# Two moves in TensorE's order of work in a fused sampling, attention and expert kernel

## What was changed

On TensorE `sample_kv` moves from behind the output and a `side` piece to directly behind the first `up`. The second `up` moves directly behind the first `down`, so that the `side` piece between them comes behind the second `up`, ahead of another `side` piece. On ScalarE the copy of that piece moves from ahead of the two ReLUs of the second half to behind them. ScalarE's other copies, that of keys and values too, keep their places.

```diff
 # TensorE, body
                     if not first:
                         up(i - 1, g, 0)
+                    if not last:
+                        sample_kv(i, g)
                     next(attn, None)
                     if g:
                         if not first:
...
                     next(side, None)
-                    if not last:
-                        sample_kv(i, g)
                     next(attn, None)
                     if gated:
                         inputs_T(i * S2 + (g + 1 - S2), 0)
                     next(attn, None)
                     if not first:
                         down(i - 1, g, 0)
-                    if g < TILES:
-                        next(side, None)
                     if not first:
                         up(i - 1, g, 1)
                     next(attn, None)
+                    if g < TILES:
+                        next(side, None)
                     next(side, None)
                     if gated:
                         inputs_T(i * S2 + (g + 1 - S2), 1)
 # ScalarE, body
                     next(fin, None)
                     next(attn, None)
-                    if g < TILES:
-                        next(side, None)
                     if not first:
                         relu(i - 1, g, 1, 0)
                         relu(i - 1, g, 1, 1)
                     next(attn, None)
+                    if g < TILES:
+                        next(side, None)
                     next(side, None)
```

## The program it belongs to

```python
# 1: 8 sample points for each of 1024 queries, bilinear, then keys and values
sampled = bilinear_sample(feature_map, sampling_points)
keys   = jnp.einsum('bnpc,dc->bnpd', sampled, W_k)
values = jnp.einsum('bnpc,dc->bnpd', sampled, W_v)
...
out = jnp.einsum('bnhp,bnphd->bnhd', attn, v).reshape(B, Nq, C)
# 2: linear attention over the 1024 queries
h = h + _L0_attn_ref(_layernorm(h, axis=-1), ...)
# 3: 16 experts, two of them weighted by the gate, all computed
h = jax.nn.relu(jnp.einsum('bsh,ehf->bsef', x, w1) + b1)
expert_out = jnp.einsum('bsef,efh->bseh', h, w2) + b2
```

## The kernel as it stood

| | |
|---|---|
| median of 3 runs | 4117.75 us |
| profiled execution, its own time | 4111.35 us |
| its span in the trace | 4109.5 us |
| TensorE busy (matmuls) | 3525.2 us, 86% of the span |
| VectorE busy | 2893.4 us, 70% |
| ScalarE busy | 2172.4 us, 53% |
| GpSimd busy | 2174.6 us, 53% |
| mean granted TensorE clock | 0.927 of full speed |
| chain of waits, share by engine | TensorE 55%, VectorE 26%, "issue" 8%, ScalarE 7% |

### Its profile

One profiled execution on the slowest core, in us unless ns is written; L12 is line 12 of the kernel. 1 busy time (PEld: TensorE's weight loads), 2 busy tenths in 40 slices (PEclk: granted clock), 3 DMA queues, 4 the chain that ended last, 5 costly groups with the idle time before them and its releaser, 6 DMA issues.

```text
span 4109.5 us, 99630 instructions
## 1 busy us (share of the span) xinstructions
PE 3525.2 (86%) x37600; PEld 3014.5 (73%) x37600; DVE 2893.4 (70%) x5239; ACT 2172.4 (53%) x4849; POOL 2174.6 (53%) x2052
## 2 busy tenths in 40 slices
PE   3567989889898989989898998989989898998887
PEld 2456778778777877778787777878777787777766
DVE  0267786867777686777778677676867768677763
ACT  1234556555555655555565555546555465555554
POOL 0477655555555455565545555554555555556500
PEclk9978999999999999999899999989999999999999
DMA  6775748375573836547384664837456383742200
GB/s 200 232 257 171 225 126 254 108 218 167 158 218 107 258 116 200 185 141 234 98 250 133 193 200 128 244 97 243 141 176 211 115 260 95 226 138 85 76 4 6
DMA packets 680772, 687.81 MB, mean 167 GB/s; under 512 B 75530, under 2 KB 598078, under 8 KB 663742
## 3 DMA queue, kind: packets, MB, share of 16 engines
q1 hardware_dynamic: 581950, 412.22, 32.9%
q0 software_dynamic: 98304, 268.57, 21.1%
HBM read 405.90 MB, written 274.73 MB: 166 GB/s over the span
## 4 chain that ended last, share of the span: by engine, by line
PE 55%; DVE 26%; issue 8%; ACT 7%; POOL 2%; DMA 1%; SPq 1%; DVEq 0%; ACTq 0%; POOLq 0%
PE st L453 10%; PE yb L612 10%; PE hb L597 7%; DVE kv_sb L1056 6%; DVE wbuf L1056 5%; PE xa L385 4%; PE kv L468 4%; PE cb L510 3%; PE xa L407 3%; ACT hid L920 3%; POOL gath L359 2%; PE st L385 2%; PE cb L385 2%; PE cb L497 2%; PE cb L564 2%
## 5 line engine op out<-in xcount | busy, mean ns | idle before, releaser
L359 POOL DMA_INDIRECT gath<-corner_map,idx x2048 | 2174.4, 1062 | 1717.4 <-DVE wbuf L1056 805.2
L1056 DVE TENSOR_TENSOR wbuf<-gath,w 128x1024 f32<-128x1024 f32 x512 | 612.1, 1219 | 232.7 <-PE st L453 159.6
L920 ACT ACTIVATE hid<-hb 128x512 f32<-128x512 f32 x1024 | 555.4, 595 | 305.9 <-PE hb L597 288.4
L612 PE MATMUL yb<-hid,w 128*64 128x128 f32 x8192 | 616.4, 297 | 113.0 <-ACT hid L920 93.4
L612 PEld LDWEIGHTS yb<-hid,w 128*64 128x64 f32 x8192 | 483.9, 147 | 212.8 <-ACT hid L920 135.4
L453 PE MATMUL st<-id_sb,wbuf 128*128 128x128 f32 x4096 | 570.1, 299 | 68.4 <-issue 37.4
L597 PE MATMUL hb<-xgT,w 64*128 64x128 f32 x8192 | 616.5, 288 | 0.0
L597 PEld LDWEIGHTS hb<-xgT,w 64*128 64x128 f32 x8192 | 518.0, 190 | 104.0 <-issue 99.8
L453 PEld LDWEIGHTS st<-id_sb,wbuf 128*128 128x128 f32 x4096 | 511.8, 155 | 99.9 <-issue 74.1
L385 PE MATMUL xa<-id_sb,img 128*128 128x128 f32 x2048 | 354.2, 300 | 124.0 <-ACT rows L711 72.6
L711 ACT ACTIVATE sampT<-st 128x512 f32<-128x512 f32 x256 | 152.6, 596 | 552.7 <-PE st L453 550.4
(11 more groups left out here) (185 smaller groups left out, 4430.1 us busy)
## 6 DMA issues: line engine op xcount, KB each, us to landing
corner_map<-rows SPq DMA_DIRECT2D x224, 1024.0 KB
img<-x_dram SPq DMA_DIRECT2D x128, 1024.0 KB
gath<-corner_map,idx POOLq DMA_INDIRECT x2048
corner_map<-rows SPq DMA_DIRECT2D x32, 960.0 KB
out_dram<-outb SPq DMA_DIRECT2D x32, 256.0 KB, 3.0
interp_sb<-interp_dram SPq DMA_DIRECT2D x1, 1024.0 KB
w<-w_dram SPq DMA_DIRECT2D x1, 512.0 KB
w<-w_dram SPq DMA_DIRECT2D x2, 252.0 KB
```

The source lines that it names most:

```text
L359: pool.indirect_dma_start(gath[s][:, p, :], None, corner_maps[par].rearrange("y x c -> (y x) c"), bass.IndirectOffsetOnAxis(idx[par][:, g, ...
L612: last = mm(yb[a * C:(a + 1) * C, 0:128], w2[:, e * C:(e + 1) * C], hid[a][:, n, :], start=(h == 0 and n == 0), stop=(h == 1 and n == 3))
L920: nc.scalar.activation(hid[a][:, :, :].rearrange("p n f -> p (n f)"), hb[a][:, :], ACT.Relu).then_inc(h_relu, 1)
L1056: return V.tensor_tensor(out_, a, b, op)
```

## Measured

New time over old: 1.0453, so slower.

The kernel takes 4303.89 us with the change (median of 4 runs, 4293.28 to 4311.54) against 4117.12 us before (median of 4): a ratio of 1.0453, with a 95% interval of 1.043 to 1.0477. It is 187 us slower. The time lies in the predicted range, near its upper end.

What follows compares the result with a forecast made beforehand. TensorE's order was taken to set the pace in the first eight steps: 0.6 + 1.15 - 0.16, about 1.6 us a step, cut to 1.2 for hidden waits, over 112 steps 134 us. Predicted 4250 us, 8 in 10 within 4180 to 4310.

Steps and rivals of the forecast that it cites:

- the moved group's wait for the buffer: First eight steps: the image group after the moved one waits 1.15 us until ScalarE's ReLUs and copy empty xa.
- 0.16 us of waiting ahead of the second down products: Quiet step on TensorE: this existing 0.16 us wait goes, taken off the added waits.
- the second up products would also wait 0.6 us for the copy of xgT: Quiet step: ScalarE ends xgT at 2165.8, down products end at 2165.2, so the second up products wait 0.6 us.
- What a quiet step gains: TensorE's work in the quiet step: the move was said to add or save nothing.
- Predicted were 1.6 us: Sum for a quiet step: 0.6 + 1.15 - 0.16, about 1.6 us; over 112 steps at most 180 us.
- steps with attention work, and steps held by VectorE, would hide the waits: First eight steps: attention work hides the first wait, VectorE-held steps hide more; 1.2 us a step instead of 1.6.
- the other eight steps would come out even: Other eight steps: copy of keys and values 0.2 to 0.3 us later, partly hidden, offset by fewer waits for yT.
- The rival: Removed waits, above all 113.0 us ahead of the down products, lie on the path: about 4070 us; faster 0.06.
- a wait too many: Quiet step: the 0.6 us wait of the second up products for ScalarE's copy of xgT.
- Predicted were 134: Total loss: 112 steps in the first eight of each pair, at 1.2 us each, 134 us.

## Afterwards

### Why the prediction was right in direction and too small

Main cause: TensorE and ScalarE now meet in one PSUM buffer in every one of the first eight steps of a pass (one turn of the loop, 16 steps). The change puts two image groups next to each other; both are written to the buffer xa, and the second has to wait until ScalarE, which first does two ReLUs, has copied the first out. That wait of TensorE for xa rose from 2.8 to 13.3 us in a pass. With the first of the two groups sent to a spare PSUM bank, and only the waits fitted to it, the changed kernel took 4087.5 us instead of 4303.9; the same bank under the kernel before was worth 8 us. The image group moved alone took 4254.9 us, 139 us of the 187; keys and values moved alone took 4142.7 us, 26 us.

- That the moved group's wait for the buffer would cost about 1.15 us in a quiet step (one without attention work; the eighth is the one shown), and 0.16 us of waiting ahead of the second down products would go: right. It waits 1.09 us, and with the image group moved alone the quiet step grew by 0.93 us, which is 1.09 less 0.16. Of that wait the ReLUs hold the copy up for about 0.4 us (the group is complete at 2270.35, the copy starts at 2270.78), and the copy itself takes 0.6 us. An earlier copy alone would not have removed it: ahead of the loop, where the groups follow one another and no ReLU stands in between, the wait for such a copy is still 0.69 us.
- That the second up products would also wait 0.6 us for the copy of xgT (the transposed expert inputs), which was thought to hold them up: wrong, and the first step that failed. Those products read the xgT that was filled one step earlier; the copy in the same step is for the next one. In the trace they start at 2268.59, directly behind the down products, while that copy runs from 2268.64. The counts that the waits of the kernel compare say the same.
- What a quiet step gains was left out, as nothing was thought to be saved: with keys and values moved alone it takes 11.73 us against 12.07, and TensorE's busy time in it falls from 11.91 to 11.57 us. The up products and keys and values, both on 64 rows, now follow each other; that this is the reason was not tried. The quiet step's sum is 1.09 - 0.16 - 0.34, about 0.6 us; measured, 0.57. Predicted were 1.6 us.
- That steps with attention work, and steps held by VectorE, would hide the waits, so that a step costs 1.2 us in the mean: wrong, and the larger part of what made the total too small. The first eight steps lost 11.7 us a pass, 1.5 each, and the quiet ones, the first and the eighth, lost least. The wait for xa was hidden in none: from the first step to the eighth it is 1.1, 1.1, 1.3, 1.1, 0.7, 4.1, 2.8 and 1.1 us, where the kernel before had only one, of 2.75 us in the sixth. In the sixth and seventh ScalarE's queue also holds operations that wait for VectorE, and the copy out of xa comes behind those too. In the seventh step the kernel after shows this on ScalarE and then on TensorE:

```profile
2255.12 0.21 ACT L903 ACTIVATE tk<-tk 128x8 f32<-128x8 f32 x1 [2.15 <-DVE tk L1056]
2255.26 1.08 ACT L920 ACTIVATE hid<-hb 128x512 f32<-128x512 f32 x2
2256.24 0.60 ACT L711 ACTIVATE rows<-xa 128x512 f32<-128x512 f32 x1
```

```profile
2253.42 0.66 PE L385 MATMUL xa<-id_sb,img 128*128 128x128 f32 x4
2256.89 1.11 PE L385 MATMUL xa<-id_sb,img 128*128 128x128 f32 x4 [2.81 <-ACT rows L711]
2257.80 1.06 PE L385 MATMUL st<-id_sb,xg 128*128 128x128 f32 x4
```

  ScalarE waits 2.15 us for VectorE's top-2 choice, then does the ReLUs, then the copy, and TensorE waits 2.81 us. Keys and values have a part in this wait: it is 1.8 us in this step with them moved alone, and 1.1 with the image group moved alone. Behind the wait its four transposes take 1.11 us instead of the 0.66 ahead of it, at a granted clock of 0.50 instead of 1.00, the lower of TensorE's two levels. The second step lost most, 3.5 us, with an ordinary wait for xa: the moved group used to be done before a wait of 2.7 us for VectorE and now comes behind it, that wait grew to 3.6 us, and the step's granted clock fell from 0.90 to 0.76. First the kernel before, then the kernel after:

```profile
2065.25 0.66 PE L385 MATMUL xa<-id_sb,img 128*128 128x128 f32 x4
...
2069.73 1.11 PE L385 MATMUL cb<-id_sb,qs 128*128 128x128 f32 x4 [2.74 <-DVE qs L1056]
```

```profile
2162.28 1.11 PE L385 MATMUL cb<-id_sb,qs 128*128 128x128 f32 x4 [3.59 <-DVE qs L1056]
2163.20 1.06 PE L385 MATMUL xa<-id_sb,img 128*128 128x128 f32 x4
2165.31 1.12 PE L385 MATMUL xa<-id_sb,img 128*128 128x128 f32 x4 [1.05 <-ACT rows L711]
```

  In this step each half of the change alone costs about 2 us, so it is not the image group's loss only.
- That the other eight steps would come out even, later copies against fewer waits for yT: wrong. The wait for yT did go, 1.6 us in the fourteenth step, but there keys and values now wait 1.5 us for the copy of the samples. The eight added 1.7 us a pass, with 2.4 us more in one step, that of the gate products, which feed the choice of experts. Its granted clock fell from 0.93 to 0.81, but the place of the slow stretch matters more than its size. In the kernel after it covers the step's head, the sampling transposes:

```profile
2361.99 3.68 PE L453 MATMUL st<-id_sb,wbuf 128*128 128x128 f32 x16
...
2368.22 1.96 PE L564 MATMUL cb<-gate_aug,xnT 65*128 65x16 f32 x16
...
2376.58 1.98 PE L612 MATMUL yb<-hid,w 128*64 128x128 f32 x16 [2.73 <-ACT hid L920]
```

  The transposes took 2.85 us before, at a granted clock of 0.67, and now it is 0.50. The gate products come 6.2 us into the step instead of 4.8, VectorE's choice follows them, ScalarE's ReLUs wait for it, and TensorE waits 2.73 us for these instead of 1.54. With keys and values moved alone the step's granted clock fell as far, to 0.83, but behind the gate products, and the step lost 0.3 us. With the image group moved alone it took 14.1 to 14.6 us in eleven of the 13 passes and 17.4 in two, 0.4 more in the mean; with the spare bank the whole change loses 0.2. That step is most of why both halves together cost about 22 us more than their sum; why the slow stretch lies at its head in every pass only then was not tried and stays open.
- The rival, that the removed waits would make it faster: they did not go. The idle time ahead of the down products grew from 113.0 to 139.2 us. Once the buffer is out of the way the image group's move does gain: with the spare bank it gave 4085.5 us, 29 us less than the kernel before. But this is not the rival's reason, as the idle time ahead of the down products is 135.1 us there. The gain lies in the first eight steps, 2.2 us a pass in sum: 1.2 and 1.3 us in the first and the sixth, against a loss of 1.3 in the second. What it is made of was not taken apart.

So the predicted range held the time partly by luck: a wait too many made the quiet step 1 us too dear, and that partly made up for waits that were not hidden. 14 passes with all three kinds of work, at 13.4 us each, make the 187 us. Predicted were 134; of the rest about 30 us lie in the first eight steps and about 24 in the others.

The Trainium skill says in "Perfetto Trace Analysis", section "Optimizing Tensor Performance" (Matmuls), that independent matmul groups should rotate through different PSUM banks, so that the copy out of one overlaps the matmuls of the next group. The runs agree: one bank for one group in five was worth 216 us here, and nothing in a pass of the kernel before, where up products stood between the two groups (241.9 us with it, 241.8 without).

### What to carry to other kernels

Before moving work next to other work of its kind, look for the buffer that both use: two neighbours on one buffer cost a round trip through the engine that empties it, and that engine's own queue, with everything it waits for, is part of the trip. If a spare bank exists at that moment, however briefly, use it with the move. A discount for steps that "have slack" needs the same walk through the rows as the quiet step; here those steps were the dear ones: none of them hid the wait, and in two the emptying engine was itself late.

### What was not expected of the hardware

Four transposes take 0.60 to 0.66 us at a granted clock of 1.00 and 1.06 to 1.11 us at 0.50. Behind the waits of 2.81, 3.59 and 4.12 us in the kernel after they took the longer time, so a wait of TensorE was paid for again after it: in the step with the 2.81 us wait the down products that follow took 1.73 us instead of 1.09. In the kernel before, the group behind a wait of 2.75 us still took 0.66 us, and only the down products after it were slow, at 1.98. With the image group moved alone the same matmuls kept TensorE busy for 37 us more, at a mean granted clock of 0.919 instead of 0.927. And the order of the pieces has a price without any wait: with keys and values directly behind the up products the quiet step's busy time on TensorE fell by 0.34 us for the same matmuls.
